# A sandwich of windowed attention and a mixture of experts: the attention stage rewritten as one uniform body per sequence, pipelined across sequences

**Profile.** One profiled execution on the slowest core, in us unless ns is written; L12 is line 12 of the kernel. 1 busy time (PEld: TensorE's weight loads), 2 busy tenths in 40 slices (PEclk: granted clock), 3 DMA queues, 4 the chain that ended last, 5 costly groups with the idle time before them and its releaser, 6 DMA issues. The chain is left out here.

```text
span 2855.3 us, 45682 instructions
## 1 busy us (share of the span) xinstructions
PE 2078.1 (73%) x12978; PEld 1583.8 (55%) x12979; DVE 1371.9 (48%) x3448; ACT 909.4 (32%) x2071; POOL 739.7 (26%) x934
## 2 busy tenths in 40 slices
PE   2777776777677776777674999999879999996000
PEld 1344444444444444444452788788669999996000
DVE  3464555545564556545553444444533333333557
ACT  1323332233323332233322333333234444443001
POOL 1222333223322333223322333423300000001762
PEclk9667766777677766777676999999989999998555
DMA  3233422343144423343132322222212222223564
GB/s 61 43 54 60 74 50 48 58 66 66 38 59 59 74 45 50 54 74 61 36 52 78 103 83 73 91 77 76 77 60 67 68 67 68 68 68 120 154 202 156
DMA packets 180103, 209.74 MB, mean 73 GB/s; under 512 B 28337, under 2 KB 146482, under 8 KB 180066
## 3 DMA queue, kind: packets, MB, share of 16 engines
q1 hardware_dynamic: 167346, 174.54, 27.8%
q0 software_dynamic: 12720, 34.75, 3.7%
HBM read 88.99 MB, written 69.34 MB: 55 GB/s over the span
## 5 line engine op out<-in xcount | busy, mean ns | idle before, releaser
L489 ACT ACTIVATE prob<-bank 128x512 f32<-128x512 f32 (+1 forms) x512 | 251.1, 544 | 484.1 <-PE bank L948 482.8
L924 PE MATMUL bank<-kS,qS 48*128 48x256 f32 (+1 forms) x1024 | 179.6, 444 | 221.2 <-DVE row_max L715 221.2
L399 POOL TENSOR_SCALAR_AFFINE_SELECT prob<-prob 128x512 f32<-128x512 f32 x256 | 164.9, 644 | 672.6 <-ACT prob L489 670.9
L2020 POOL DMA_INDIRECT f_y<-yg_scratch,index x128 | 125.8, 983 | 622.8 <-DVE index L2058 578.5
L924 PEld LDWEIGHTS bank<-kS,qS 48*128 48x128 f32 x1024 | 116.0, 279 | 305.6 <-DVE row_max L715 283.0
L1827 DVE TENSOR_TENSOR b_h<-b_silu,bank 128x352 f32<-128x352 f32 x136 | 70.9, 521 | 336.8 <-ACT b_silu L1779 336.8
L963 PE MATMUL bank<-prob,v_sb 128*32 128x256 f32 (+1 forms) x2048 | 214.5, 506 | 0.0
L1353 POOL DMA_INDIRECT xg_scratch<-rows,pos x128 | 130.1, 1016 | 317.2 <-DVE pos L1508 281.2
L1881 PE MATMUL bank<-wgu_h,bxT_h 128*128 x544 | 191.2, 351 | 15.1 <-DVE bxT_l L1822 6.7
L712 DVE COPY_PREDICATED bank<-from_prev,bank 128x512 f32<-128x512 int32 x192 | 133.4, 695 | 141.0 <-PE bank L924 137.3
L715 DVE TENSOR_REDUCE row_max<-bank 128x4 f32<-128x512 f32 x256 | 176.9, 691 | 44.4 <-PE bank L924 35.0
(11 more groups left out here) (311 smaller groups left out, 5139.0 us busy)
## 6 DMA issues: line engine op xcount, KB each, us to landing
bx<-xg_scratch SPq DMA_DIRECT2D x136, 128.0 KB, 2.0
yg_scratch<-b_y SPq DMA_DIRECT2D x136, 128.0 KB, 1.7
kS<-qk_h SPq DMA_DIRECT2D x128, 128.0 KB, 5.9
qS<-qk_h SPq DMA_DIRECT2D x128, 128.0 KB, 8.0
x_in<-in_L_attn_x_dram SPq DMA_DIRECT2D x16, 512.0 KB, 3.5
kS<-qk_l SPq DMA_DIRECT2D x64, 128.0 KB, 6.8
qS<-qk_l SPq DMA_DIRECT2D x64, 128.0 KB, 8.9
x_res<-in_L_attn_x_dram SPq DMA_DIRECT2D x16, 512.0 KB, 3.5
```

Of the source, the lines that this page charges most:

```text
L399: op = e.affine_select(out=own, in_=own, compare_op=ALU.is_gt, fill=0.0, base=0, pattern=[[0, HG], [1, P]], channel_multiplier=-1)
L489: e.activation(prob[:, u % SLOTS, 2 * hp:2 * hp + 2, 0:w], src[:, :, 0:w], ACT.Exp, scale=SCALE).then_inc(keyed.frees[hp], 1)
L924: op = e.matmul(SB[:, par, hh * WIN + lo:(hh + 1) * WIN], qS[rows, tile, b * P:(b + 1) * P], kS[rows, tile, k0:k0 + w], start=(b > 0), sto ...
```

**Timings so far.**

- median of 3 runs: 2890.73 us (2880.72 to 2892.46)
- profiled execution, its own time: 2857.07 us
- its span, first to last instruction: 2855.3 us
- TensorE matmul busy: 2078.1 us (73%)
- TensorE weight load busy: 1583.8 us (55%)
- VectorE busy: 1371.9 us (48%)
- ScalarE busy: 909.4 us (32%)
- GpSimd busy: 739.7 us (26%)

**Task.**

```
qkv = x @ qkv_w + qkv_b                       # 16 heads of 16
scores = q @ k.T / 4, allowed where 0 < dist <= 128
local = softmax(scores) @ v
pooled = x.reshape(B, 64, 8, 256).mean(axis=2)
rq = x @ rq_w + rq_b; rk, rv = split(pooled @ rkv_w + rkv_b)   # 4 latent heads of 16
remote = (softmax(rq @ rk.T / 4, earlier chunks only) @ rv) @ rout_w + rout_b
gate = sigmoid(local @ gl_w + remote_h @ gr_w)          # per token and head
return (gate * local + (1 - gate) * remote) @ out_w + out_b
```

**Modification.** Each engine's stream becomes `body(i, buf)`, one loop over the 16 units, called for i from -2 to 17. In body i run the units of sequence i; from unit 9 on the windows of sequence i+1 take the place of those that are left; in units 0 to 2 the last three weighings of sequence i-1. Between them are laid the projections, values and latents of i+1, the transposes, gates, mixing and output projection of i-1, the residual and second norm of i-2, and the first norm and transposes of x of i+2. The function `live` leaves out sequences that don't exist. The loop takes two bodies per turn, since `kS`, `qS` and `v_sb` get two buffers. Edges are unrolled (4 bodies at either end).

PV shrinks from two banks to one, and the bank won is a third for small results. `Banks` gives way to `Rounds`, which counts uses of three banks whose tiles belong to different sequences. The transposed local part and the remote part no longer go to PV and KB: they go tile by tile to the small banks (`turn_local`, `remote`) and are copied by ScalarE to `loc` and `rem` (`keep_local`, `keep_remote`). Gates are computed once per sequence in place of twice, and work on `loc` and `rem` in place. `qk_h` and `qk_l` keep one half of the heads at a time. Both norms are applied by ScalarE as `scale * x + bias` in place (`normed`), with the bias from a small VectorE operation (`shifts`). The DMA of maxT moves from SyncE to ScalarE's queue. Latent keys and values share one tile. Some constants move into other tiles' space.

```diff
+            uses = [["k0", "v0", "v2", "r1", "r2", "k1", "lT0", "xT1", "mix1", "out1"],
+                    ["q0", "v1", "r0", "v3", "r3", "q1", "xT0", "mix0", "out0", "ls1"],
+                    ["m1", "rkv", "a0", "a1", "m2", "a2", "a3", "rq", "m3", "lT1", "lo", "m0", "ls0"]]
+            stage = {name: 1 for names in uses for name in names}
+            stage.update({name: 0 for name in ("xT0", "xT1")})
+            stage.update({name: 2 for name in ("m1", "m2", "m3", "lT0", "lT1", "lo")})
+            stage.update({f"{kind}{n}": 3 for kind, count in (("a", T), ("r", T), ("mix", 2), ("out", 2)) for n in range(count)})
+            front = Rounds(uses, stage, SEQS, [sem(f"front_full{b}") for b in range(3)], [sem(f"front_free{b}") for b in range(3)])
+            FB = [psum[6], psum[7], psum[5]]
+            PV = psum[4]
 ...
+                    def body(i, buf):
+                        if live(i + 2):
+                            load_x(i + 2)
+                        if live(i + 1):
+                            spread_heads(i + 1, 1 - buf, 0)
+                        if live(i - 2):
+                            store_x1(i - 2)
+                        if live(i + 1):
+                            spread_heads(i + 1, 1 - buf, 1)
+                        if live(i - 2):
+                            store_xn2(i - 2)
+                        if live(i - 1):
+                            load_residual(i - 1)
 ...
-                    def minus_max(i, g):
+                    def minus_max(i, buf, g):
                         act.wait_ge(*front.filled(i, f"m{g}"))
                         act.wait_ge(max_placed[g], 16 * i)
                         e.activation(maxT[:, g, :], FB[front.bank(f"m{g}")][0:HG * T, 0:P], ACT.Copy,
                                      scale=-1.0).then_inc(front.free(f"m{g}"), 1)
+                        act.wait_ge(*front.read(i, f"m{g}"))
+                        act.dma_start(qS[TERMS:P:PAIR, buf, 2 * g:2 * g + 2, :].bitcast(f32), maxT[:, g, :].bitcast(f32)).then_inc(max_placed[g], 16)
+
+                    def normed(k, i, tile, ts):
+
+                        act.wait_ge(shift_known[k // 2], i + 1)
+                        if k == 2:
+                            act.wait_ge(stored, 32 * i + 16)
+                        for t in ts:
+                            op = e.activation(tile[:, t, :], tile[:, t, :], ACT.Identity, scale=rstd[:, k, t:t + 1],
+                                              bias=shift[:, k // 2, t:t + 1])
+                        if ts[-1] == T - 1:
+                            op.then_inc((xn_ready, xn2_ready)[k // 2], 1)
 ...
+                            act.wait_ge(*front.filled(i - 1, "a3"))
+                        e.activation(pvT[:, g, :], PV[:, :], ACT.Copy).then_inc(pv_read, 1)
 ...
+                    def keep_local(i, t):
+                        act.wait_ge(*front.filled(i, f"a{t}"))
+                        act.wait_ge(gated, 4 * i)
+                        e.activation(loc[:, t, :, :], FB[front.bank(f"a{t}")][:, :].rearrange("p (n w) -> p n w", w=PAD)[:, :, 0:HD + 2],
+                                     ACT.Copy).then_inc(front.free(f"a{t}"), 1)
+
+                    def keep_remote(i, t):
+                        act.wait_ge(*front.filled(i, f"r{t}"))
+                        act.wait_ge(mixed_ready, 2 * i)
+                        if not isinstance(i, int) or i > 0:
+                            act.wait_ge(*front.filled(i - 1, "mix1"))
+                        e.activation(rem[:, t, :], FB[front.bank(f"r{t}")][:, 0:DA], ACT.Copy).then_inc(front.free(f"r{t}"), 1)
 ...
+                    def body(i, buf):
+                        prev, nxt = i - 1, i + 1
+                        before, after = i - 2, i + 2
+                        for u in range(UNITS):
+                            if u == 0 and live(before):
+                                keep_att(before, 1)
+                            if u == 3 and live(prev):
+                                keep_pv(prev, G - 1)
+                            if u in (7, 11, 15) and live(i):
+                                keep_pv(i, (u - 7) // T)
+                            if u == 4 and live(prev):
+                                keep_local(prev, 0)
+                                keep_remote(prev, 0)
+                            if live(i):
+                                exps(i, u)
+                            if u == 0 and live(nxt):
 ...
+                    def shifts(k, i):
+
+                        dve.wait_ge(rstd_ready[k], i + 1)
+                        e.scalar_tensor_tensor(shift[:, k // 2, :], mv[:, k, :, 0], -1.0, rstd[:, k, :], ALU.mult, ALU.mult
+                                               ).then_inc(shift_known[k // 2], 1)
 ...
+                    def gate_mix(i, p):
+
+                        ts = slice(2 * p, 2 * p + 2)
+                        local = loc[:, ts, :, 0:HD]
+                        remote = rem[:, ts, 0:D].rearrange("p t (n d) -> p t n d", d=HD)
+                        for part, weight in ((local, inverse), (remote, least)):
+                            e.tensor_tensor(part, part, weight[:, ts, :].unsqueeze(3).to_broadcast([P, 2, HEADS, HD]), ALU.mult
+                                            ).then_inc(gated, 1)
+                        if p == 1:
 ...
-                            pe.wait_ge(pv_read, G * i + max(g - 1, 0))
-                            if g < 2:
-                                pe.wait_ge(pv_used, 2 * i)
+                            pe.wait_ge(pv_read, G * i + g)
                         for h in range(HG):
-                            op = e.matmul(PV[h * PAD:(h + 1) * PAD, g % 2, b * P:b * P + w], v_sb[:, b, g * HG + h, :],
+                            op = e.matmul(PV[h * PAD:(h + 1) * PAD, b * P:b * P + w], v_sb[:, buf, b, g * HG + h, :],
 ...
+                    def body(i, buf):
+                        prev, nxt, after = i - 1, i + 1, i + 2
+                        for u in range(UNITS):
+                            if u + AHEAD < UNITS:
+                                if live(i):
+                                    window(i, buf, u + AHEAD)
+                            elif live(nxt):
+                                window(nxt, 1 - buf, u + AHEAD - UNITS)
+                            if live(i):
+                                keyed_scores(i, buf, u)
+                            if u >= LAG:
+                                if live(i):
+                                    weigh_values(i, buf, u - LAG)
+                            elif live(prev):
+                                weigh_values(prev, 1 - buf, UNITS + u - LAG)
+                            if u == 0 and live(nxt):
+                                project(nxt, 1, 0)
+                            if u == 1:
+                                if live(i):
+                                    turn_max(i, 1)
+                                if live(nxt):
+                                    project(nxt, 0, 0)
+                            if u == 2 and live(nxt):
+                                values(nxt, 0)
+                                latent_pool(nxt)
+                            if u == 3:
+                                if live(nxt):
+                                    values(nxt, 1)
+                                    values(nxt, 2)
+                                if live(prev):
+                                    turn_local(prev, 0)
+                                    remote(prev, 0)
+                            if u == 4:
+                                if live(prev):
+                                    turn_local(prev, 1)
+                                    remote(prev, 1)
+                                if live(nxt):
+                                    values(nxt, 3)
+                            if u == 5:
+                                if live(i):
+                                    turn_max(i, 2)
+                                if live(prev):
+                                    turn_local(prev, 2)
+                                    remote(prev, 2)
+                            if u == 6:
+                                if live(prev):
+                                    turn_local(prev, 3)
+                                    remote(prev, 3)
+                                if live(nxt):
+                                    latent_queries(nxt)
+                            if u == 7 and live(nxt):
+                                project(nxt, 1, 1)
+                            if u == 8 and live(nxt):
+                                project(nxt, 0, 1)
+                            if u == 9 and live(i):
+                                turn_max(i, 3)
+                                turn_latents(i, 0)
+                            if u == 10:
+                                if live(i):
+                                    turn_latents(i, 1)
+                                if live(after):
+                                    turn_x(after, 0)
```

(19 more changed lines are left out.)

952 lines of the change are left out of this document (451 added, 501 removed).

**Outcome.** Run time went down by 18.0%.

| | before | after | ratio |
|---|---|---|---|
| median | 2887.25 us (2880.72 to 2892.46) | 2368.59 us (2354.16 to 2380.54) | 0.8202 [0.8153, 0.8252] |
| the same pair on a second chip | 2857.99 us | 2332.21 us (2328.24 to 2340.03) | 0.8158 [0.8129, 0.8188] |
| on a third | 2856.86 us | 2326.54 us (2319.32 to 2342.51) | 0.8135 [0.8109, 0.816] |
| profiled execution (span) | 2857.07 us (2855.3) | 2367.95 us (2366.2) | |

The forecast was 2456 us, between 2320 and 2640. Two single executions, one of the kernel before (3048.69 us, beside the pair on the second chip) and one of norm_dve_no_turns (2661.55 us), ran at a mean granted clock of 0.66 and are left out of the ratios.

What follows compares the result with a forecast made beforehand. Bound: attention's serial order, then TensorE by its clock. Work 58.5 plus waits 4.3 gave a 63 us period; attention's end 1123 against 1557.9 (-435) took 2857.1 to 2422, plus 33.7: 2456 us, range 2320 to 2640.

Steps and rivals of the forecast that it cites:

- The bound: In attention, three pieces in series (18.5, 44.5, 29.2 us), each with a half-idle engine, set the 92.17 us period.
- TensorE's work at full clock: TensorE's work for one attention sequence, always at the higher clock level: 50.3 us, hardly altered by the change.
- The new waits: TensorE's waits per period for banks, ScalarE's evacuations and longer VectorE units 9 and 10: 4.3 us, bounded by 0 and 10.
- The clock: TensorE's mean granted clock in the new body: 0.83, stretching 50.3 us of work to 58.5 us a period.
- always high: Rival: TensorE's clock stays high in every body, period 54.6 us, total 2322 us; chance 0.14.
- The sum: Attention's end: start 91.1, fourteen bodies 882, first body 57, last 48, tail 45, together 1123 us against 1557.9.
- The 33.7 us between profile and median: Whole program: the profiled execution before lay 33.7 us below the runs' median; added to 2422 us for the forecast.
- VectorE and ScalarE: Busy time per attention period: VectorE falls from 49.4 to 43.6 us, ScalarE rises from 30.2 to 39.4 us.
- The weighed rule: Skill's rule against normalising on ScalarE: costs ScalarE 3.9 us, saves VectorE 2.8 or 5.2; neither sets the period.
- Moved DMAs: Spread of heads beside the units: 12 us a half, covered by 20; rival of late maxT DMA, 2552 us, chance 0.06.
- The bank ring: Rival: 33 fills per sequence of three shared banks each wait for evacuation; period 106 us, about 3150 us; chance 0.06.
- Doesn't pipeline: Rival: the next sequence's windows wait for spread keys in each body; period about 90 us, no change; chance 0.02.

Runs made afterwards that it cites:

- norm_dve_no_turns: The changed kernel with its loop laid out in full and both normalisations moved back to VectorE: 2344.19 us, ratio 0.8132 to the kernel before.
- windows_in_series: The changed kernel with the next sequence's first windows, maxima and latent scores put back at the body's end: 2612.04 us, ratio 0.9136 to the kernel before.
- no_turns: The changed kernel with its loop of two bodies laid out in full on all five engines: 2298.28 us, ratio 0.8052 to the kernel before.
- loop_of_four: The changed kernel with four bodies per loop turn instead of two, so two jumps back: 2353.99 us, ratio 0.8162 to the kernel before.
- norm_on_dve: The changed kernel, loop kept, with both normalisations moved back from ScalarE to VectorE: 2357.42 us, ratio 0.8234 to the kernel before.

**Why the prediction was right, and where its steps were off.**

**The bound** was read rightly: the order, not an engine's work. With the order changed and the work kept, TensorE is 92% busy, and windows_in_series, with the order half undone, loses over half of the gain. TensorE's clock came out just above the 0.75 to 0.9 named as a sign, and one of its gaps just over 3 us (3.08, at a jump).

**TensorE's work at full clock,** put at 50.3 us from busy times and granted clocks, measures 48.9 to 49.3 at a clock of 1.00: right within 3%, in part by luck. The sum divides each piece by 1 plus 0.7 times its share at the lower level, as if that were a share of the work; the rule used for the new period (work in that time at 0.59 of the speed) gives 52.7 us from the same rows, 7% too much. **The new waits,** put at 4.3, are 58.6 - 53.9 = 4.7 us in the first trace and some 5.4 by the list of no_turns. Their parts differ: the first weighing of a group waits twice 0.6 to 0.7 as forecast, turn_local(2) for m2 0.5 to 0.6 as forecast, xT1 1.2 in place of 0.4, latent_queries not at all, the row maxima 1.1 in the first trace and 0.4 in no_turns in place of 1.6, and GpSimd's mix, not foreseen, 0.8.

**The clock was the mis-sized term.** I took c = 0.83, the middle of the old period and the seam, and from it 8.2 us. It was 0.91 to 0.92, and the fall cost 53.9 - 49.2 = 4.7 us. Halfway between two old stages was no estimate of a new one: the body came out like the seam (0.92 in the earlier trace rows), and where it falls, in units 12 to 14, it does so in some periods only. The rival "always high" gave 54.6 us a period, and the periods in which the clock stayed up take 54.2 to 55.0. That it fits so closely is luck too: its work is 1.1 us too long and its waits 1.1 too short (49.2 + 5.4).

**The turn of the loop was missed altogether.** I put nothing on it, and the trace of before has no row for it. At the prices of loop_of_four five turns cost 30 to 35 us. The traces show where engines stand still, not why; the Trainium skill (Runtime: NRT & Kernel Launch, Instruction fetch mechanics) says that a taken branch whose target lies outside the small window of fetched instructions breaks the sequential prefetch and stalls, and that full unrolling is preferred where possible. The rows agree (2.2 to 3.4 us on TensorE at each jump in three traces of the changed kernel, none in no_turns); what happened in the fetch no run shows.

**The sum.** From body 0 to the last weighing I had 57 + 882 + 48 = 987 us and it took 1009.0 - 94.3 = 914.6, 72 less, or 4.5 a body: in a period without a jump the clock's term is 3.5 smaller, the work 1.1, the waits 0.4 larger. The five periods with a jump (60.9 to 65.9 us) gave some of it back, the two periods behind the last jump (54.2 and 54.7) won it again. Body 0 started 3.2 us later than put, since the first window waited 4.06 us for the spread; the tail took 1045.7 - 1009.0 = 36.8 in place of 45. Together -77, and 1123 - 77 = 1046. The 33.7 us between profile and median were a chip: where before takes 2857, after takes 2327 to 2332, where it takes 2887, 2369. The trace of after comes from the slower kind, with 23 of those us in the experts' stages: 2422 - 77 + 23 = 2368 us is what the profiled execution took, and the median lies 0.6 above it.

**VectorE and ScalarE.** 43.6 was put for VectorE and 44.7 came. The gates' small operations, put 1 us cheaper, add up to 3.6 us against 3.7 before. And of the four multiplications by the gates two take 0.68 us, as put (0.69), and two 1.11 to 1.13, which makes 0.8 us more:

```profile
594.65 1.13 DVE L905 TENSOR_TENSOR loc<-loc,gate_s 128x512 f32<-128x512 f32 x1
595.70 1.11 DVE L905 TENSOR_TENSOR rem<-rem,gate_s 128x512 f32<-128x512 f32 x1
596.74 0.68 DVE L905 TENSOR_TENSOR loc<-loc,gate_s 128x512 f32<-128x512 f32 x1
597.34 0.68 DVE L905 TENSOR_TENSOR rem<-rem,gate_s 128x512 f32<-128x512 f32 x1
...
595.19 1.08 POOL L447 TENSOR_SCALAR_AFFINE_SELECT prob<-prob 128x512 f32<-128x512 f32 x1
```

All 28 long ones of this trace run while a select or mix of GpSimd runs; 28 of the 36 short ones do not. GpSimd's select beside the second long one took 1.08 us, the one before it 0.63.

For ScalarE 39.4, with DMA issues, against 36.1 busy. Its rows (answer to the earlier trace rows):

```profile
L524 ACT ACTIVATE x_res<-x_res,shift_x,rstd 128x256 f32<-128x256 f32 x4 | 2.2, 594 | 0.7 <-ACT maxT L513 0.7
L524 ACT ACTIVATE x_in<-x_in,shift_x,rstd 128x256 f32<-128x256 f32 x4 | 2.2, 592 | 0.0
L622 ACT ACTIVATE lat<-lat 128x1024 f32<-128x1024 f32 x2 | 2.1, 1058 | 1.5 <-ACT maxT L513 1.5
L575 ACT ACTIVATE loc<-bank 128x288 f32<-128x288 f32 x4 | 1.6, 412 | 0.9 <-PE bank L1174 0.7
L583 ACT ACTIVATE rem<-bank 128x272 f32<-128x272 f32 x4 | 1.6, 398 | 0.2
```

The evacuations are 0.40 to 0.41 as put. The normalising activation takes 0.593, not 0.491: the second pointer costs 0.10, near the lower of my bounds (0.491 and 0.982). The Trainium skill (ScalarE: Activation LUTs, What ACT_TABLE_LOAD costs) gives 186 ns and 0.833 ns per element, and 93 ns for each pointer operand; that makes an estimate of 0.585. The DMA issues are not counted as busy, but ScalarE's idle time after minus_max, three instances in these rows, is 0.7 to 0.8 each rather than 0.50. That is 0.8 too little for the normalisation and some 0.9 for the issues; on the other side instructions that follow each other closely overlap in the record, and busy time counts the overlap once (all rows of ScalarE in this period add up to some 40 us against 36.1 busy, before to 32.5 against 30.2).

**The weighed rule** is where a sentence of mine failed. I wrote that whether VectorE or ScalarE normalises, neither sets the period and the sum is the same. It isn't: VectorE's 3.4 us land in units 8 to 13, where gates and mixing lie too, and TensorE waits there for row maxima. Shares over a period (48 of 58 us) hide that, as shares over a program hide a stage. The rule of the Trainium skill (ScalarE: Activation LUTs, Rules for kernel authors: VectorE for plain adds and multiplies) would have kept the normalisation there, and norm_on_dve, which does, is 1.3% slower; here the measurement decides against it.

**Moved DMAs.** The spread beside the units costs TensorE no wait after the start; keyed scores wait for maxT's DMA in 7 of the 13 periods of no_turns, once each, 0.2 to 0.8 us, where the rival put 2 us three times a period. That rival is out. **The bank ring** would have decided from a mean wait of 0.9 us per fill; in no_turns the waits on banks of the ring that I can name (xT1 1.2, a2 0.6, lT1 0.3) make 2.1 us over 33 fills, 0.06 each. **Doesn't pipeline** is out by the period.

What stays open: why the clock falls in units 12 to 14 of some bodies and not in others, with the same instructions and the same short waits (54.6 and 58.6 us in the same place of two kernels, 54.6 and 58.1 in that of two executions of one); and whether loop_of_four is faster than the changed kernel, which did not run beside it.

**What to carry to other kernels.**

When stages in series are laid into each other, sum each engine's work at full clock and add the short waits of the new order: that gave 54.6 us, and the chip gave 54.2 to 55.0 wherever the clock stayed up; the clock deserves its own range, since it alone was 4.7 us here. Look at a loop's jump back as at a stage of its own when the body around it has little idle time left: it cost 6 to 7 us here, and in windows_in_series, whose body waits more, periods with a jump were 1 to 4 us longer than those without. And before moving work to the engine that is less full, or back, ask which units it lands in: 3.4 us more on an engine 80% busy cost 1.9 us as waits, and 1.5 more where the clock fell with them; 2.1 us less on it brought nothing.

**What of the hardware was not expected.**

At a jump back of the loop TensorE stood still for 2.2 to 3.4 us, ScalarE 2.6 to 2.9, VectorE 4.3 to 5.6 (three traces of the changed kernel), and with the slower work behind it a jump cost 6 to 7 us of a 54.6 us body; laid out in full, the same instructions ran without such waits. TensorE at a granted clock of 1.00 went through waits of up to 1.2 us without a fall in thirteen periods in a row (no_turns), while in the kernel with the loop the clock fell to 0.50 for 10 us after waits no longer than these. And one multiplication on VectorE, fp32 128x512 with both inputs in SBUF, took 0.68 us, or 1.1 and more, the longer ones all while GpSimd worked.
